# Two mixture-of-experts layers around attention and a recurrence: tile weights by register address, row places read in place, normalisation and additions changing engines

### What does this kernel compute?

```python
x = L0_attn_hidden_states                      # (16, 256, 128), float32
x = x + 0.5 * L0_ffn(layernorm(x))             # 8 experts, argmax routing, gelu, 128 -> 512 -> 128
x = x + L0_attn(layernorm(x))                  # conv of 4 taps, q/k/v, pooled by two cumsums, gelu MLP
x = x + 0.5 * L0_ffn(layernorm(x))             # the same 8 experts again
x = x + 0.5 * L1_ffn(layernorm(x))             # 16 experts with a capacity of 320 rows, softmax gate, relu
x = x + L1_attn(layernorm(x))                  # state = a * state + u W_b, then W_c and a layernorm
x = x + 0.5 * L1_ffn(layernorm(x))
return x
```

### What does the change do?

A tile's first weights are now loaded from memory by SP, at an address built from a register, into the ring `w1s`; the resident `W01` and VectorE's copy are gone. The scatter home reads the row's place out of the tile's input buffer (`xi`, `xe`) instead of out of a copied column, so the copies `tix` and `eid` are gone, the buffers `y` have rows of 128 instead of 132, and an input buffer is held until its scatter has landed (rings of 8 and 6 instead of 6 and 4). The expert ring has 9 buffers instead of 10, but 5 instead of 2 are loaded once the first pass's tiles are transposed. All three normalisations of the attention move wholly to ScalarE; the additions `axb` and `axb2` move from GpSimd to VectorE. All step lists are ordered anew; steps of the attention's chunks 0 and 1 now stand among the tiles of the first pass.

```diff
     "pe": """
...
-tup.29 tup.30 tup.31 tdown.29 tdown.30 tdown.31 aturn1.0 tturn.32 tup.32 tturn.33 aconv.0 tturn.34 tup.33 tdown.32 tturn.35 tup.34 tup.35 tdown.33
...
+tdown.20 tup.22 tturn.23 tdown.21 tup.23 tturn.24 aturn1.0
...
+av.0 tup.34 tdown.33 tturn.35 aturn2.1 tdown.34 aq.1 ak.1 tup.35 aturn3.0 tturn.36 av.1 tdown.35 tturn.37 tup.36 tturn.38 tup.37 tturn.39 tup.38
...
-        W01 = sb("W01", [P, E0 * F])
-        NXI, NXH, NX, NW1, NHT, NYT, NXB = 6, 3, 3, 4, 4, 4, 4
+        NXI, NXH, NX, NW1, NHT, NYT, NXB = 8, 3, 3, 4, 4, 4, 4
-        YT = ring("yt", NYT, [P, ROW])
+        YT = ring("yt", NYT, [P, P])
-        NW, NXE, NEN, NXET, NYTT, NYE = 10, 4, 2, 2, 2, 3
-        WX = ring("wx", 2, [P, 2 * F])
-        WE = [w[:, :] for w in WX] + [w[:, i * 2 * F:(i + 1) * 2 * F] for w in (W01, W02) for i in range(4)]
+        NW, NXE, NEN, NXET, NYTT, NYE = 9, 6, 2, 2, 2, 3
+        NWX = NW - 4
+        WX = ring("wx", NWX, [P, 2 * F])
+        WE = [w[:, :] for w in WX] + [W02[:, i * 2 * F:(i + 1) * 2 * F] for i in range(4)]
...
-        y = [dram(f"y_{i}", NT * P) for i in range(2)]
+        y = [dram(f"y_{i}", NT * P, P) for i in range(2)]
...
-            e.dma_start(W01[:, :], w01).then_inc(sem("cw"), 16)
...
-                        SP.wait_ge(sem("tix"), i - NXI + 1)
+                        SP.wait_ge(sem(f"home{(i - NXI) % NYT}"), turns(i - NXI, NYT))
...
+                elif stage == "tw":
+                    g = group_of(i)
+                    SP.wait_ge(sem("rte"), 3 * (g + 1))
+                    r0 = expert_of(e, g, i - TILE0[g])
+                    if i >= NW1:
+                        SP.wait_ge(sem("tup"), i - NW1 + 1)
+                    e.dma_start(W1[i % NW1][:, :], w01[bass.ds(r0 * P, P), :]).then_inc(sem(f"tw{i % NW1}"), 16)
...
-                    e.dma_start(X[:, c * CT:(c + 1) * CT, :], y_v[min(n, 1)][c]).then_inc(sem(f"y{c}"), 16)
+                    e.dma_start(chunk(c), y_v[min(n, 1)][c]).then_inc(sem(f"y{c}"), 16)
...
-                    if i >= 2 and i < NW:
+                    if i < NWX:
+                        SP.wait_ge(sem("tturn"), TILE0[2])
+                    elif i < NW:
                         SP.wait_ge(sem("tdown"), TILE0[4])
...
-                elif stage == "tw":
-                    g = group_of(i)
-                    DVE.wait_ge(sem("rte"), 3 * (g + 1))
-                    DVE.wait_ge(sem("cw"), 64)
-                    r0 = held[i] = expert_of(e, g, i - TILE0[g])
-                    if i >= NW1:
-                        DVE.wait_ge(sem("tup"), i - NW1 + 1)
-                    e.tensor_copy(W1[i % NW1][:, :], W01[:, bass.ds(r0 * F, F)]).then_inc(sem("tw"), 1)
...
-                    e.tensor_copy(YT[i % NYT][:, R_ID:ROW].bitcast(U32), XI[i % NXI][:, R_ID:ROW].bitcast(U32)).then_inc(sem("tix"), 1)
...
-                    normal(lambda j: HN[i % NA][:, j, :], lambda j: X[:, i * CT + j, 0:P], sm, CT, off=8).then_inc(sem("anorm1"), 1)
+                    minus_mean(sm[:, 20:24], sm, sm[:, 8:12]).then_inc(sem("anorm1"), 1)
...
-                    normal(lambda j: HN[i % NA][:, j, :], lambda j: X1[i % NA][:, j, :], sm, 2).then_inc(sem("anorm2"), 1)
...
-                    normal(lambda j: HN[i % NA][:, j, :], lambda j: A0[i % NA][:, j, :], sm, 2).then_inc(sem("anorm3"), 1)
+                elif stage == "axb":
...
+                    e.tensor_tensor(XU[i % NA][:, :, :], chunk(i), row(V_BU), ALU.add).then_inc(sem("axb"), 1)
+                elif stage == "axb2":
...
+                    e.tensor_tensor(xu, xu, A0[i % NA][:, :, :], ALU.add).then_inc(sem("axb2"), 1)
...
+                elif stage == "anormA1":
+                    ACTE.wait_ge(sem("anorm1"), 2 * (i + 1))
...
+                    normal(lambda j: HN[i % NA][:, j, :], lambda j: X[:, i * CT + j, 0:P], SMA[0][i % NA], range(CT), 8, 20).then_inc(sem("anormA1"), 1)
...
-                    normal(lambda j: HN[i % NA][:, j, :], lambda j: X1[i % NA][:, j, :], SMA[1][i % NA], (2, 3)).then_inc(sem("anormA2"), 1)
+                    normal(lambda j: HN[i % NA][:, j, :], lambda j: X1[i % NA][:, j, :], SMA[1][i % NA], range(CT)).then_inc(sem("anormA2"), 1)
...
-                    home(y[i >= TILE0[2]], yt[:, :], yt[:, R_ID:ROW].bitcast(U32)).then_inc(sem(f"home{i % NYT}"), 16)
+                    home(y[i >= TILE0[2]], yt[:, :], XI[i % NXI][:, R_ID:ROW].bitcast(U32)).then_inc(sem(f"home{i % NYT}"), 16)
```

More of the change, by code:

```diff
@@ L60 @@
[L60 to L63, removed]
@@ new lines @@
+tw.35 fill.9 tload.36 tw.36 tload.37 tload.38 tw.37 tw.38 fill.10 tload.39 tload.40 tw.39 tload.41 tload.42 tw.40 fill.11 tw.41 tw.42 tload.43 tw.43
+tw.44 tw.45 tload.44 tload.45 wload.0 wload.1 wload.2 wload.3 wload.4 yload.2 yload.3 yload.4 yload.5 yload.6 yload.7 tw.46 tw.47 tw.48 tw.49 tload.46
+tload.47 tload.48 tload.49 tload.50 tload.51 tload.52 tload.53 tw.50 tw.51 tw.52 tw.53 tload.54 tw.54 tload.55 tw.55 tw.56 tload.56 tload.57 tw.57
+tload.58 tw.58 tload.59 tw.59 tload.60 tw.60 tw.61 tload.61 tw.62 tload.62 tw.63 tload.63 tload.64 tw.64 tw.65 tload.65 tload.66 tload.67 tw.66 tw.67
@@ new lines @@
+tload.68 tw.68 tload.69 tw.69 tw.70 tw.71 tload.70 tload.71 tw.72 tw.73 tload.72 tw.74 tw.75 tload.73 tload.74 tw.76 tload.75 tload.76 tload.77 tw.77
+tload.78 tw.78 tload.79 tw.79 yload.8 tload.80 yload.9 yload.10 yload.11 yload.12 tw.80 tw.81 tload.81 tw.82 tload.82 tw.83 tload.83 tw.84 tload.84
+tload.85 tw.85 tload.86 tw.86 tload.87 tload.88 tw.87 tload.89 tw.88 tw.89 tw.90 tload.90 tload.91 tw.91 yload.13 yload.14 yload.15 wload.5 wload.6
+wload.7 wload.8 eload.0 eload.1 eload.2 eload.3 eload.4 eload.5 wload.9 wload.10 eload.6 wload.11 eload.7 wload.12 eload.8 wload.13 eload.9 wload.14
@@ new lines @@
+wload.15 eload.10 eload.11 wload.16 eload.12 wload.17 eload.13 wload.18 eload.14 wload.19 wload.20 eload.15 wload.21 wload.22 wload.23 wload.24
+yload.16 yload.17 yload.18 yload.19 yload.20 yload.21 yload.22 yload.23 store.0 store.1 store.2 store.3 store.4 store.5 store.6 store.7 eload.16
+eload.17 eload.18 eload.19 eload.20 eload.21 wload.25 wload.26 wload.27 eload.22 wload.28 eload.23 wload.29 eload.24 wload.30 eload.25 eload.26
+wload.31 eload.27 eload.28 eload.29 eload.30 eload.31""",
+    "pe": """
@@ new lines @@
+aup.16 pturn.11 aup.17 aup.18 aup.19 pscore.11 adown.4 aturn2.5 aturn1.6 pturn.12 aq.5 pscore.12 aconv.6 rrank.2 av.5 aturn1.7 ak.5 rbase.2 aconv.7
+aturn3.5 aturn2.6 aq.6 av.6 ak.6 aturn4.5 aup.20 aturn2.7 aturn3.6 aup.21 aup.22 aup.23 aq.7 ak.7 adown.5 aturn4.6 av.7 pturn.13 aup.24 aturn3.7 aup.25
+aup.26 aup.27 pscore.13 adown.6 aturn4.7 pturn.14 aup.28 pscore.14 tturn.46 aup.29 tup.46 tturn.47 aup.30 tturn.48 tup.47 tdown.46 tup.48 tdown.47
+tturn.49 aup.31 tturn.50 tup.49 tup.50 tturn.51 adown.7 tturn.52 tdown.48 tturn.53 tdown.49 tup.51 tup.52 pturn.15 tturn.54 tdown.50 tturn.55 tdown.51
@@ new lines @@
+pscore.15 tup.53 tup.54 tdown.52 rrank.3 tturn.56 tup.55 tdown.53 rbase.3 tdown.54 tdown.55 tup.56 tturn.57 tup.57 tturn.58 tdown.56 tturn.59 tup.58
+tup.59 tturn.60 tdown.57 tdown.58 tdown.59 tturn.61 tup.60 tup.61 tdown.60 tturn.62 tdown.61 tup.62 tturn.63 tturn.64 tup.63 tdown.62 tturn.65 tup.64
+tdown.63 tup.65 tturn.66 tdown.64 tup.66 tturn.67 tdown.65 tup.67 tturn.68 tdown.66 tturn.69 tup.68 tup.69 tdown.67 tdown.68 tturn.70 tdown.69 tturn.71
+tup.70 tup.71 tturn.72 tdown.70 tup.72 tdown.71 tdown.72 tturn.73 tturn.74 tup.73 tturn.75 tup.74 tup.75 tturn.76 tdown.73 tdown.74 tup.76 tturn.77
@@ new lines @@
+tdown.75 tup.77 tturn.78 tdown.76 tup.78 tturn.79 tdown.77 tup.79 tturn.80 pturn.16 tdown.78 tup.80 pscore.16 tdown.79 tdown.80 tturn.81 qrank.0
+pturn.17 tup.81 tturn.82 pturn.18 pturn.19 pturn.20 tturn.83 tup.82 pscore.17 tturn.84 tup.83 tdown.81 tturn.85 pscore.18 pscore.19 tdown.82 tdown.83
+qrank.1 tturn.86 tup.84 tup.85 tturn.87 tup.86 tturn.88 pscore.20 tdown.84 tturn.89 tdown.85 tdown.86 qrank.2 tup.87 tup.88 tturn.90 tup.89 tturn.91
+tdown.87 qrank.3 tdown.88 tup.90 tup.91 tdown.89 qrank.4 tdown.90 tdown.91 pturn.21 pturn.22 pscore.21 pturn.23 pscore.22 pscore.23 qrank.5 qrank.6
@@ new lines @@
+qrank.7 eturn.0 eup.0 eup.1 eup.2 eup.3 eturn.1 edown.0 eup.4 eup.5 eup.6 eup.7 eback.0 eturn.2 edown.1 eup.8 eup.9 eup.10 eup.11 eback.1 eturn.3
+edown.2 eup.12 eup.13 eup.14 eup.15 eturn.4 eback.2 edown.3 eup.16 eup.17 eup.18 eup.19 eturn.5 eback.3 edown.4 eup.20 eup.21 eup.22 eup.23 eturn.6
+eback.4 edown.5 eup.24 eup.25 eup.26 eup.27 eturn.7 eback.5 edown.6 eup.28 eup.29 eup.30 eup.31 eturn.8 eback.6 edown.7 eturn.9 eup.32 eback.7 eup.33
+eup.34 eup.35 eturn.10 eup.36 edown.8 eup.37 eup.38 eup.39 eback.8 eup.40 edown.9 eturn.11 eup.41 eup.42 eup.43 eup.44 eup.45 eup.46 eup.47 edown.10
@@ new lines @@
+rC1.7 rC2.7 qrank.13 pturn.30 pscore.30 pturn.31 pscore.31 qrank.14 qrank.15 eturn.16 eturn.17 eup.64 eturn.18 eup.65 eup.66 eup.67 eup.68 edown.16
+eup.69 eup.70 eup.71 eup.72 eup.73 eup.74 eup.75 edown.17 eback.16 eturn.19 edown.18 eback.17 eup.76 eup.77 eup.78 eup.79 eturn.20 eback.18 edown.19
```

(111 more changed lines are left out.)

239 lines of the change are left out of this document (59 added, 180 removed).

### What did one profiled run look like?

One profiled execution on the slowest core, in us unless ns is written; L12 is line 12 of the kernel. 1 busy time (PEld: TensorE's weight loads), 2 busy tenths in 40 slices (PEclk: granted clock), 3 DMA queues, 4 the chain that ended last, 5 costly groups with the idle time before them and its releaser, 6 DMA issues.

```text
span 765.1 us, 13674 instructions
## 1 busy us (share of the span) xinstructions
PE 605.9 (79%) x3648; PEld 488.9 (64%) x3648; DVE 505.6 (66%) x2043; ACT 305.3 (40%) x925; POOL 412.6 (54%) x411
## 2 busy tenths in 40 slices
PE   6558888996899986999998940899984875199996
PEld 5447788984557963699898840566752664167663
DVE  5864586779899778776777770354556988235553
ACT  2124355454345421445558530332424643234330
POOL 1647754555226257337756776064564578515455
PEclk9999999997999898999999955799996958589998
DMA  9664474612000001103242154164543122225110
GB/s 335 238 208 158 131 201 106 166 34 72 1 0 1 2 22 46 40 9 85 72 116 74 39 168 182 39 180 126 149 128 118 53 61 77 69 72 154 40 44 13
DMA packets 52507, 73.21 MB, mean 96 GB/s; under 512 B 11154, under 2 KB 37561, under 8 KB 52048
## 3 DMA queue, kind: packets, MB, share of 16 engines
q1 hardware_dynamic: 42320, 57.63, 25.5%
q0 software_dynamic: 10112, 14.71, 6.1%
HBM read 43.89 MB, written 33.91 MB: 102 GB/s over the span
## 4 chain that ended last, share of the span: by engine, by line
PE 52%; DVE 16%; issue 11%; POOL 9%; DMA 8%; ACT 3%; SPq 1%; DVEq 0%; ACTq 0%; POOLq 0%
PE ps L673 9%; PE ps L680 9%; PE ps L606 8%; PE ps L598 7%; POOL xs L1215 6%; PE ps L525 3%; PE ps L620 3%; PE ps L556 3%; DMA y<-yt 3%; PE ps L655 2%; PE ps L648 2%; PE ps L663 2%; DVE sma L711 2%; DMA x<-xs 1%; PE ps L589 1%
## 5 line engine op out<-in xcount | busy, mean ns | idle before, releaser
L1215 POOL DMA_INDIRECT xs<-X,IDX x128 | 127.6, 997 | 54.3 <-issue 39.0
L1128 ACT ACTIVATE ht<-ps,CL 128x128 f32<-128x128 f32 x368 | 102.4, 378 | 95.3 <-PE ps L598 90.4
L1219 POOL DMA_INDIRECT y<-yt x92 | 92.3, 1004 | 59.1 <-DVE yt L927 26.9
L606 PE MATMUL ps<-W,ht 128*128 x736 | 100.8, 285 | 9.5 <-ACT ht L1128 6.0
L598 PE MATMUL ps<-xt,w1s 128*128 128x128 f32 x736 | 97.9, 283 | 4.1 <-DVE yt L927 2.8
L606 PEld LDWEIGHTS ps<-W,ht 128*128 128x128 f32 x736 | 90.7, 195 | 16.4 <-issue 16.0
L598 PEld LDWEIGHTS ps<-xt,w1s 128*128 128x128 f32 x736 | 90.7, 197 | 6.3 <-issue 4.2
L1212 POOL TENSOR_TENSOR sma<-sma,MH 128x4 f32<-128x4 f32 (+1 forms) x40 | 47.3, 1183 | 62.8 <-DVE sma L718 50.5
L1219 POOL DMA_INDIRECT y<-xu x48 | 45.8, 954 | 55.9 <-DVE xu L1037 39.4
L1219 POOL DMA_INDIRECT out<-xu x48 | 45.8, 954 | 55.3 <-DVE xu L1037 37.8
L1181 ACT ACTIVATE hb<-ps 128x320 f32<-128x320 f32 x64 | 27.5, 435 | 99.9 <-PE ps L673 90.4
(11 more groups left out here) (156 smaller groups left out, 1231.5 us busy)
## 6 DMA issues: line engine op xcount, KB each, us to landing
W<-in_w1x SPq DMA_DIRECT2D x24, 512.0 KB, 3.8
X<-y SPq DMA_DIRECT2D x24, 264.0 KB, 4.2
xi<-xs SPq DMA_DIRECT2D x92, 66.0 KB
xs<-ZB SPq DMA_DIRECT2D x32, 165.0 KB
x<-xs SPq DMA_DIRECT2D x32, 132.0 KB, 2.2
W<-in_w SPq DMA_DIRECT2D x2, 2048.0 KB, 12.7
wx<-in_w1x SPq DMA_DIRECT2D x8, 512.0 KB, 3.9
X<-in_x SPq DMA_DIRECT2D x8, 264.0 KB, 5.1
```

What stands on the lines that cost most here:

```text
L606: r = e.matmul(ps[TILE_BANKS[i % len(TILE_BANKS)]][:, 0:P], HT[i % NHT][:, c, :], W02[:, bass.ds(r0 * F + c * P, P)], start=(c == 0), stop ...
L1128: r = e.activation(HT[i % NHT][:, c, :], ps[TILE_BANKS[i % len(TILE_BANKS)]][:, c * P:(c + 1) * P], ACT.Gelu, bias=CL[:, bass.ds(r0 * 4 + ...
L1215: return e.indirect_dma_start(dst, bass.IndirectOffsetOnAxis(ap=IDX[:, n:n + 1], axis=0), X[:, n, :], None, bounds_check=hi, oob_is_err=False)
L1219: return e.indirect_dma_start(dst, bass.IndirectOffsetOnAxis(ap=ix, axis=0), src, None, bounds_check=NT * P - 1, oob_is_err=False)
```

### How long did it take before?

| what | before |
|---|---|
| median of 3 runs | 766.3 us (762.4 to 768.85) |
| profiled execution | 766.45 us; span 765.1 us, mean granted TensorE clock 0.908 |
| TensorE matmuls busy | 605.9 us, 79% of the span |
| VectorE busy | 505.6 us, 66% |
| ScalarE busy | 305.3 us, 40% |
| GpSimd busy | 412.6 us, 54% |
| chain that ended last | PE 52%, DVE 16%, issue 11%, POOL 9%, DMA 8%, ACT 3% |
| copy of a row's place, `yt<-xi`, VectorE | 92 of them, 147 ns each |
| 128x512 addition on VectorE (`x<-ps,a`) | 688 ns each |
| memory read / written | 43.89 MB / 33.91 MB |

### What was predicted before the run?

The prediction took TensorE to bound the tile passes, VectorE the attention and loads the experts' start. Its terms, 3 + 10 + 5 + 2 = 20 us, took 766 to 746 us, 8 times in 10 between 731 and 764.

### What happened to the run time?

New time over old: 0.9952, so close to no change.

The changed kernel takes 763.48 us (median of 39 runs) and the kernel before 766.91 us (39 runs): ratio 0.9952, 95% interval [0.9936, 0.9968], 3.7 us. It is faster, but by less than a fifth of what was forecast. Every ratio here compares runs in the fast state only, with runs of the kernel before taken beside them, so it differs a little from the quotient of the medians.

What follows compares the result with a forecast made beforehand.

Steps and rivals of the forecast that it cites:

- The tile passes limited by TensorE: Both tile passes: TensorE is the limit, so taking about 53 us of copies off VectorE gains only 3 us.
- The way to a slower kernel: First 46 tiles: 24 MB of new loads, 0.6 us wait each, 28 us, about 774 us; slower by over 1%: 0.10.
- The attention, 10 us: Attention: VectorE is the limit; its work falls or moves ahead until TensorE is close to the limit, gaining 10 us.
- VectorE's net 9 us: Attention: VectorE loses 64 normalisations, 20 us, and gains 16 additions, 11 us: 9 us net.
- The experts' start, 5 us: Where the experts begin: 4 weight blocks of 512 KB instead of 8 compete with the rows' loads, gaining 5 us.
- The start, 2 us: Kernel start: no 2 MB load of weights any more, gaining 2 us.

### Why was the prediction wrong?

**The main cause.** The forecast was a gain of 20 us, the measurement 3.7. The largest cost that was found is the memory traffic of the streamed weights, which the forecast named as a way to lose and gave no term in its sum: with each weight load cut from 256 KB to 2 KB and everything else kept, the changed kernel went from 0.9952 to 0.9864 of the kernel before, so the traffic costs 6.7 us. The second is that a tile's input buffer is held until its scatter has landed: with 12 buffers instead of 8 the changed kernel went to 0.9913, 3.0 us. With both relieved it stood at 0.9831, a gain of 13 us; the other 7 us are terms that were sized too high, and no run takes them apart.

Where it went missing shows in the spans of the profiled executions. From the first tile to the end of the second pass the forecast had 13 us (3 for the tile passes, 10 for the attention); the changed kernel gained 2.3 us there (-6.5 up to the second pass, +4.2 in it), and with the 2 KB loads it gained 10.5.

**The tile passes limited by TensorE, without a term for the loads: the failed step.** The forecast held that TensorE was the limit there (35.7 of 40 us busy), that 53 us less VectorE work would give 3 us, and its sum had nothing for the 92 loads that take the copies' place. VectorE did lose the work, but TensorE fell to 32.0 of 40 us in the first pass, and the second pass went from 109.4 to 113.6 us. With the 2 KB loads it took 110.0 us. So in this pass the traffic took 3.6 us, and without the traffic it still shows no gain from the VectorE work taken away (110.0 against 109.4 before), where 3 us were forecast over both passes. With 12 buffers it took 111.6 us with the full traffic and 111.0 us with the 2 KB loads: more buffers seem to hide most of it in this pass (one profiled execution each).

The clock is not what holds the first tiles back. From 40 to 120 us the granted clock was 0.98 before and 0.80 in the changed kernel, which got through 388 matmuls instead of 462. With 12 buffers it was 0.96 there, and TensorE got through 399.

How the traffic acts is shown only in part. VectorE waited 4.1 us in all for tiles' rows before, 16.4 us in the changed kernel and 9.3 us with the 2 KB loads; for landed scatters 10.6, 14.4 and 11.4 us. A row load of 66 KB now shares SP's queue with a 256 KB block per tile, and from 320 to 440 us the DMA engines are busy 0.56 of the time instead of 0.23. With 12 buffers a row load took 2.8 us to land with the full traffic and 2.0 us with the 2 KB loads. But 12 buffers alone also cut the wait for rows, to 10.4 us, and gave back only 3.0 us, so the share of each wait in the 6.7 us stays open.

The Trainium skill, "DMA: Bandwidth & Descriptors", section "Queues, rings and completion order", states that on each DMA engine descriptors are consumed in ring order; by that rule a row load issued behind a weight block on the same queue starts after it. The trace agrees in direction (2.8 against 2.0 us to land), but no run here put the two on different queues, so sharing the queue and sharing the DMA engines are not told apart. The Trainium skill, "DMA: Bandwidth & Descriptors", section "Anatomy of one DMA — SWDGE (gpsimd) path", states that a semaphore wait happens on the issuing sequencer. The trace agrees: SP, which issues both kinds of load in one list, stood 47.3 us at the wait for landed scatters between 49 and 440 us, and with 12 buffers 23.2 us there, but 85.9 instead of 59.3 us at the weight loads.

**The way to a slower kernel, 0.6 us of waiting for weights in each of the first 46 tiles: the cost was real, the size and the wait were not.** It asked for 28 us in the first pass. Cutting the loads to 2 KB gave 4.6 us in the first pass and attention together, and TensorE never waited directly for weights in the profiled execution; the delay comes by way of other waits.

**The attention, 10 us: too large, and the reason wrong.** From the first tile to the second pass the kernel gained 6.5 us, and 11.1 us with the 2 KB loads. The forecast took VectorE for the limit of the attention from one window (37.9 of 40 us); over 120 to 320 us VectorE was busy 169.7 us and TensorE 170.8 of 200, so neither stood out. It then priced VectorE's net 9 us as if they lay on the path. Moving the normalisations to ScalarE and the additions to VectorE alone, in the old order, took 18 us of VectorE work out of that stretch and made the kernel 9.3 us slower (1.0122). ScalarE now does four normalisations of 0.48 us in a row, where two engines had done two each for two of the three and VectorE all four for the first. In the chain of waits from 163 to 340 us ScalarE's normalisations, those of the residual included, have 19.7 us, where ScalarE's had 1.4 us and VectorE's 5.7 before. In the changed kernel, with its new lists, ScalarE's have 2.7 us of that chain, and putting the engines back as they were cost 14 us. So what the swap is worth depends on the order of the steps, and busy time doesn't foretell it. How much the placing of steps by hand added to these two runs was not measured.

**The experts' start, 5 us: half of it came.** From the last tile to the first expert matmul it went from 48.1 to 45.4 us, 2.7 us, and the wait for a row load at 499.5 us left the chain. The pass itself went from 83.7 to 82.5 us; TensorE is busy all of 500 to 540 us there, where it had been busy 38.4 of 40 us before, so little was left to win. No run undid this part alone.

**The start, 2 us: nothing came.** The first tile goes up at 50.7 us instead of 49.8, though 2 MB less is loaded ahead of it. The last thing that TensorE waits for there is a load of constants. SP issues it at 40.1 us behind eight row loads, where it was 38.8 us behind six, and it lands 9.2 us later (9.7 before); TensorE waits 2.5 us for it, and the 2 MB of weights are on neither chain.

```profile
40.10 9.25 DMA KC<-in_consts
```

**The recurrence and the second expert pass, not in the forecast:** they went from 102.4 to 105.7 us and from 84.5 to 81.6. The first can't be put down to the change with confidence: kernels with the very same code in that stretch took from 101.7 us (the attention's engines put back) to 107.1 us (12 buffers and 2 KB loads). The second is not explained by any run here.

Summed over the profiled spans: +0.9 at the start, -6.5 up to the second pass, +4.2 in it, -2.7 to the experts, -1.2, +3.3 and -2.9 behind, -4.9 in all.

### What carries over to other kernels?

A copy taken off an engine that is not the limit need not gain anything; ask what replaces it. Here 41 us of copies on an engine with room became 24 MB of loads on the queue that also brings every tile's rows, and these cost 6.7 us. In a kernel that runs fixed lists, a change of engines has no price apart from its order: the same swap cost 9 us in the old lists, and in the new ones taking it out cost 14 us. Loading the weights per tile in the old lists, with the loads placed by hand, cost 39 us. So a part of such a change, tried in lists that were not ordered for it, doesn't tell its worth in the whole.
